# Graph network kernel, first stage: reordered instructions, one power for the scale of sup, part of x + b0 on GpSimd, addresses alike modulo 512

## The chip, the cores and the metric

The kernel runs on 1 core of one Trainium2 chip. The metric is the time of one execution on the device in microseconds; the median of 3 runs of the kernel before is 86.47 us (86.47 to 86.63).

## The reference

Two graph layers over 256 nodes with 512 features and 4096 edges (src, dst, weight). `_layernorm` has no gain or bias.

```
h  = relu(layernorm(x))                         # layer 0
adj = zeros(256, 256); adj[src, dst] = 1; adj += eye
d   = rsqrt(adj.sum(axis=1))
x   = x + d * (adj @ (d * (h @ W0))) + b0       # "sup" is h @ W0

h   = relu(layernorm(x))                        # layer 1
xn  = layernorm(h) * gamma + beta
A   = -dinv[row] * edge_weight * dinv[col], summed over edges
T0 = xn, T1 = A T0, Tk = 2 A T(k-1) - T(k-2)
out = sum over k of Tk @ cheb_W[k].T + cheb_b
x   = x + xn @ lin_W.T + lin_b + leaky_relu(out)
```

## The kernel before

The program is written out by hand, one instruction list per engine, with semaphores between them; nothing plans or reorders it, so the order of the text is the order of each queue. The 256 nodes are two halves (h or q = 0, 1) of 128 partitions. Every float32 product is made of three products of rounded parts (high times high, low times high, high times low), so most operands exist as `_hi` and `_lo`.

**Counting.** The edges are 32 chunks of 128. VectorE compares src and dst with an iota into one-hot rows (`onehot`, L411: 8 single chunks, then 6 groups of four). TensorE multiplies the one-hots (`count`, L660, two matmuls of 256 columns to a chunk), which gives the adjacency counts; VectorE makes `adj` of them (L470). Twelve matmuls on a zeroed tile `warm` (L672) run ahead of the counting; VectorE clears `warm` first (L397).

**Layer 0.** ScalarE makes the mean and u = relu(x - mean) (L310, L313), TensorE turns u (`turn`, L678), ScalarE and VectorE make `t_hi`, `t_lo`, and `w_hi[0]` (L279), `w_lo[0]` (L440) from W0. `sup` is eight matmuls each of t_hi w_hi (L708), t_lo w_hi (L708) and t_hi w_lo (L733). Between them stand four tiny matmuls for the degree (L724). ScalarE copies the degree to `deg0` (L327); GpSimd raises the variance (`rs`, L257) and the degree (`dn`, L260) to the power -0.5; VectorE multiplies the two into `sup_scale` (L478), with which ScalarE makes `sup_hi` (L334) and VectorE `sup_lo` (L482). The aggregation (L763) is eight matmuls in the order sup_hi[0], sup_lo[0], sup_hi[1], sup_lo[1], two each. VectorE adds b0 to both halves of x (`add_bias`, L451) and makes `x1` (L492).

**The weighted adjacency.** `weighted(first, chunks)` (L749) takes two matmuls of 512 columns to a chunk: stationary `src_r`, a copy of the src one-hots that GpSimd's queue loads in six groups (8, 8, 4, 4, 4, 4 chunks; `src_group`, L243; from chunk 16 on a group waits for ring places to come free), moving `wdst_r`, the dst one-hots times the high and the low part of the edge weight (ScalarE L303, VectorE L427; `LOW_BY_ACT` says whose chunk a low part is). Its chunks are independent work that TensorE does where layer steps would leave it waiting: 12 chunks behind the aggregation, then the transposes of xn, 2 chunks, `z_first(1)` (eight matmuls t_hi w_hi), 2 chunks, `z_second(1)` (t_lo w_hi, which waits for both `t_lo` of L534), `z_low(1)`, all of slot 2, and the last 16 chunks.

**Layer 1.** The layer norms of x1 (L496 to L514), the transposes, `t_hi` and `t32` with gamma and beta (ScalarE L359, VectorE L524), `t_lo` (L534); then five weight matrices and the linear one, each with its high and low part, and four steps `propagate` (L827) with the Chebyshev matrix `p_hi`, `p_lo`. The high part of the first of these matrices, `w_hi[1]`, is loaded by a casting DMA of GpSimd's queue (`cast_high(1)`, L247), behind the two first loads of src_r and ahead of the third.

SBUF tensors lie one behind the other in the order of their declarations; small pads set where the next ones begin.

Of the kernel before, what the change touches and what calls it, by code (L numbers as in the profile page):

```python
# [29 lines left out]
P = 128  # L30
# [10 lines left out]
SRC_RING = 16  # L41
LOW_BY_ACT = [0, 1, 2, 3, 8, 9, 10, 11, 12, 13]

# [17 lines left out]
def build(nc, x, edges, edge_w, w0, wt, cols, rows, out):  # L61
    ctx = ExitStack()
    with ctx:
# [3 lines left out]
        def sem(name):  # L67
# [19 lines left out]
        iota = sb("iota", [P, N], BF16)  # L87
        warm = sb("warm", [P, N], BF16)
        eye = sb("eye", [P, P + N], F32)
# [18 lines left out]
        deg0 = sb("deg0", [P, NH], F32)  # L108
        dn = sb("dn", [P, NH], F32)
        sup_scale = sb("sup_scale", [P, NH], F32)  # L110
        degw = sb("degw", [P, NH], F32)
# [6 lines left out]

        sb("pad_edges", [P, 8], F32)
        edge_mem = ExitStack()  # L120
# [45 lines left out]
        edges_cast, ew_hi_made, ew_ready = sem("edges_cast"), sem("ew_hi_made"), sem("ew_ready")  # L166
        warm_made = sem("warm_made")
        onehots = sem("onehots")
# [5 lines left out]
            "stats_made", "mv_made", "u_made", "ve_made", "rs_made", "eps1_made"))  # L174
        xb_made = sem("xb_made")
        mean_made, sq_made = sem("mean_made"), sem("sq_made")
# [49 lines left out]
        def _(pool):  # L226
# [28 lines left out]
            pool.wait_ge(half_made, 1)  # L255
            pool.wait_ge(ve_made, 1)
            nc.gpsimd.tensor_tensor(rs[:, 0], ve[:, 0], half_neg[:], ALU.pow).then_inc(rs_made, 1)  # L257

            pool.wait_ge(deg_copied, 1)
            nc.gpsimd.tensor_tensor(dn[:], deg0[:], half_neg[:], ALU.pow).then_inc(dn_made, 1)  # L260

            cast_high(1)
            src_group(2)
# [10 lines left out]
        def _(act):  # L274
# [22 lines left out]
            def wdst(part, chunks):  # L297

                scale, made = ((ew_hi[:].bitcast(F32), wdst_hi), (ew_lo[:], wdst_lo_act))[part]
                act.wait_ge(ew_ready, 1)  # L300
                for c in chunks:
                    act.wait_ge(onehots, c + 1)
                    nc.scalar.activation(wdst_r[:, c, part], onehot[:, c // QUAD, 1, c % QUAD], ACT.Copy,  # L303
                                         scale=scale[:, c:c + 1]).then_inc(made, 1)
# [3 lines left out]
            for h in range(NH):  # L308
                act.wait_ge(in_x[h], 16)
                nc.scalar.activation(scratch[:], x_sb[:, h], ACT.Copy, scale=-1.0 / D,  # L310
                                     accum_out=x_nmean[:, h:h + 1]).then_inc(mean_made, 1)
                act.wait_ge(mean_made, h + 1)
                nc.scalar.activation(u[:, h], x_sb[:, h], ACT.Relu, bias=x_nmean[:, h:h + 1]).then_inc(u_made, 1)  # L313
            high_of_w0(0)
            for i in range(2):
# [4 lines left out]
            for h in range(NH):  # L320
                nc.scalar.activation(scratch[:], x_sb[:, h], ACT.Square, bias=x_nmean[:, h:h + 1],
                                     accum_out=x_sq[:, h:h + 1]).then_inc(sq_made, 1)
                act.wait_ge(sq_made, h + 1)
            wdst(0, range(4))
            wdst(1, range(2))
            act.wait_ge(deg_done, 1)
            nc.scalar.activation(deg0[:], deg_ps[:, 0:2 * NH].rearrange("p (h t) -> p h t", t=2)[:, :, 0],  # L327
                                 ACT.Copy).then_inc(deg_copied, 1)
            wdst(1, range(2, 4))
            wdst(0, range(4, 8))  # L330
            for h in range(NH):
# [3 lines left out]
                                     scale=sup_scale[:, h:h + 1]).then_inc(suphi_made, 1)  # L335
            for c in (8, 9):
                wdst(0, range(c, c + 1))
                wdst(1, range(c, c + 1))
            wdst(0, range(10, 11))

            act.wait_ge(mean1_made, 1)
            nc.scalar.activation(u[:, 0], x1[:, 0], ACT.Relu, bias=x1_nmean[:, 0:1]).then_inc(u1_made_act, 1)
            for h in range(NH):
                act.wait_ge(mean1_made, h + 1)
                if h:
                    act.wait_ge(sq1_made, h)
                nc.scalar.activation(scratch[:], x1[:, h], ACT.Square, bias=x1_nmean[:, h:h + 1],
                                     accum_out=x1_sq[:, h:h + 1]).then_inc(sq1_made, 1)
            wdst(1, range(10, 11))
            for c in (11, 12, 13):  # L350
                wdst(1, range(c, c + 1))
                wdst(0, range(c, c + 1))

            act.wait_ge(in_cols, 16)
# [12 lines left out]

            wdst(0, range(14, 18))
            high(2)
# [26 lines left out]
        def _(dve):  # L396
            nc.vector.memset(warm[:], 0.0).then_inc(warm_made, 1)  # L397
            dve.wait_ge(iota_made, 1)
# [76 lines left out]
            low(0, 1)  # L475
            dve.wait_ge(rs_made, 1)
            dve.wait_ge(dn_made, 1)
            nc.vector.tensor_tensor(sup_scale[:], dn[:], rs[:, 0], ALU.mult).then_inc(sscale_made, 1)  # L478
            wdst_low(4, 4)
            for h in range(NH):  # L480
                dve.wait_ge(suphi_made, h + 1)
                nc.vector.scalar_tensor_tensor(out=sup_lo[:, h], in0=sup_ps[h][:], scalar=sup_scale[:, h:h + 1],  # L482
                                               in1=sup_hi[:, h].bitcast(F32), op0=ALU.mult,
                                               op1=ALU.subtract).then_inc(suplo_made, 1)
            add_bias(1)


            dve.wait_ge(dn_made, 1)
            for h in range(NH):
                dve.wait_ge(agg_done, h + 1)  # L490
                dve.wait_ge(xb_made, h + 1)
                nc.vector.scalar_tensor_tensor(out=x1[:, h], in0=agg_ps[h][:], scalar=dn[:, h:h + 1],  # L492
# [19 lines left out]
            for h in range(NH):  # L512
                dve.wait_ge(rs_made, 2)
                nc.vector.tensor_scalar(u[:, h], u[:, h], mv[:, h, 0:1], rs[:, 1, h:h + 1],  # L514
                                        ALU.subtract, ALU.mult).then_inc(xn_made, 1)

            wdst_low(14, 2)

            dve.wait_ge(in_cols, 16)
# [46 lines left out]
            low(2, 1)  # L566
            wdst_low(16, 4)
            wdst_low(20, 4)
# [88 lines left out]
        def _(pe):  # L657
# [11 lines left out]

            pe.wait_ge(warm_made, 1)  # L670
            for _ in range(WARM_MATMULS):
                nc.tensor.matmul(aw_ps[0][:, 0:N], warm[:, 0:P], warm[:], start=True, stop=True)  # L672

# [12 lines left out]
            turn(1, u_made, turned)  # L686
            count(12, 12)

# [25 lines left out]

            pe.wait_ge(thi_made, 2)
            pe.wait_ge(whi_made, PIECE)
            times_weight(sup_ps, 0, 0, [(0, 0)], True, False)
            count(24, 8).then_inc(counted, 1)
            times_weight(sup_ps, 0, 1, [(0, 0)], True, False)
            pe.wait_ge(adj_made, NH)  # L720
# [5 lines left out]
            mm.then_inc(deg_done, 1)  # L726
            pe.wait_ge(tlo_made, 2)
            for h in range(NH):
                times_weight(sup_ps, 0, h, [(1, 0)], False, False)
            for h in range(NH):  # L730
# [28 lines left out]
            for q in range(NH):  # L759
                for part, made, tile in ((0, suphi_made, sup_hi), (1, suplo_made, sup_lo)):  # L760
                    pe.wait_ge(made, q + 1)
                    for h in range(NH):
# [4 lines left out]

            weighted(0, 12)
            pe.wait_ge(tlo_made, 2)
            for h in range(NH):  # L770
                turn(h, xn_made, xturned)
            weighted(12, 2)

# [68 lines left out]
            z_first(1, z_ps[4])  # L842
            weighted(14, 2)
            z_second(1, z_ps[4])
            z_low(1, z_ps[4], y_done)
            z_high(2, z_ps[3])
            z_low(2, z_ps[3])
            weighted(16, 16)
            z_high(3, z_ps[2])
# [44 lines left out]
```

## Time and profile before

| | us |
|---|---|
| median of 3 runs | 86.47 |
| the profiled execution | 86.51 |
| its span, first to last instruction | 84.7 |
| TensorE (PE) busy | 81.1 (96%) |
| weight loads (PEld) busy | 65.3 |
| VectorE (DVE) busy | 65.9 (78%) |
| ScalarE (ACT) busy | 48.1 |
| GpSimd (POOL) busy | 9.7 |

The profiled execution spends 1.8 us outside its span. Times in the profile are microseconds from the start of the span unless marked ns; L440 is line 440 of the kernel. Matmuls are pipelined: the distance between the starts of two matmuls is what one costs, while its printed length (392 ns for 512 columns) is longer.

### The profile page before, as it was taken

Reading aid. Unit: us, or ns where it says so; the run is one execution under the profiler, and the core shown is the slowest. Engines: PE = TensorE matmul, PEld = TensorE weight load, DVE = VectorE, ACT = ScalarE, POOL = GpSimd, SP = SyncE. Lnnn points to the kernel's source line nnn. Section 1 sums busy time; section 2 is a strip of 40 time slices with the busy share of each in tenths; the row PEclk is TensorE's granted clock in tenths of the full one; section 3 lists DMA queues with packets and bytes.
Section 4 is the critical chain, followed back from the end, with each engine's and each line's share of the span. In section 5 each row is a group of like instructions: output and inputs, shape, how many; then the busy total and the mean of one; then the engine's idle time right before and its main releaser. Section 6 shows DMA issues by size and latency. Waiting matters only on the chain.

```text
span 84.7 us, 1182 instructions
## 1 busy us (share of the span) xinstructions
PE 81.1 (96%) x398; PEld 65.3 (77%) x398; DVE 65.9 (78%) x113; ACT 48.1 (57%) x92; POOL 9.7 (11%) x20
## 2 busy tenths in 40 slices
PE   5999999999999999999999999999999999999970
PEld 3679877784887788888888888888788888888960
DVE  3799998997995899999999057690587598796670
ACT  6194999778799799999900190740545220220400
POOL 6100333440026202000000030000000000000000
PEclk9999999999999999999999999999999999999999
DMA  0885189999999972999600860003910000000033
GB/s 15 255 263 228 19 165 334 397 402 398 393 389 421 426 261 87 225 376 313 249 5 7 250 239 0 0 0 77 374 44 8 0 0 0 0 0 0 0 124 124
DMA packets 6805, 14.54 MB, mean 172 GB/s; under 512 B 784, under 2 KB 1040, under 8 KB 6800
## 3 DMA queue, kind: packets, MB, share of 16 engines
q1 hardware_dynamic: 5152, 9.23, 34.9%
q0 software_dynamic: 1648, 5.24, 17.8%
q8 instruction: 3, 0.05, 0.2%
q14 instruction: 2, 0.02, 0.1%
HBM read 9.75 MB, written 0.52 MB: 121 GB/s over the span
## 4 chain that ended last, share of the span: by engine, by line
PE 96%; DVE 1%; issue 0%
PE bank L708 30%; PE bank L749 17%; PE bank L827 13%; PE bank L797 11%; PE bank L660 10%; PE bank L815 3%; PE bank L672 3%; PE bank L763 3%; PE bank L678 2%; PE bank L733 2%; PE bank L724 1%; DVE res L654 1%; PE bank L837 0%; DVE warm L397 0%
## 5 line engine op out<-in xcount | busy, mean ns | idle before, releaser
L440 DVE TENSOR_TENSOR w_lo<-raw,w_hi 128x1024 fp32r<-128x1024 f32 x14 | 16.4, 1218 | 0.0
L749 PE MATMUL bank<-wdst_r,src_r 128*128 128x512 f32 x64 | 15.4, 392 | 0.0
L303 ACT ACTIVATE wdst_r<-onehot,ew_hi 128x256 fp32r<-128x256 bf16 x32 | 13.9, 500 | 0.0
L749 PEld LDWEIGHTS bank<-wdst_r,src_r 128*128 128x128 f32 x64 | 11.9, 188 | 2.5
L708 PE MATMUL bank<-w_hi,t_hi 128*128 128x512 f32 x52 | 13.5, 397 | 0.0
L708 PE MATMUL bank<-w_hi,t_lo 128*128 128x512 f32 x52 | 13.2, 394 | 0.0
L708 PEld LDWEIGHTS bank<-w_hi,t_lo 128*128 128x128 f32 x52 | 9.7, 188 | 2.2
L708 PEld LDWEIGHTS bank<-w_hi,t_hi 128*128 128x128 f32 x52 | 9.5, 188 | 2.2 <-issue 0.3
L295 ACT ACTIVATE w_hi<-raw 128x1024 fp32r<-128x1024 f32 x10 | 10.0, 1052 | 1.2 <-DMA raw<-wt 1.2
L797 PE MATMUL bank<-w_lo,t_hi 128*128 128x512 f32 x40 | 10.0, 391 | 0.0
L411 DVE TENSOR_TENSOR onehot<-iota,ed 128x512 bf16<-128x512 bf16 (+1 forms) x14 | 9.8, 762 | 0.0
L660 PE MATMUL bank<-onehot 128*128 128x256 bf16 x64 | 9.0, 300 | 0.0
L797 PEld LDWEIGHTS bank<-w_lo,t_hi 128*128 128x128 f32 x40 | 7.4, 188 | 1.6
L660 PEld LDWEIGHTS bank<-onehot 128*128 128x128 bf16 x64 | 6.7, 107 | 1.8 <-issue 0.3
L427 DVE TENSOR_TENSOR wdst_r<-onehot,ew_lo 128x1024 fp32r<-128x1024 bf16 (+1 forms) x6 | 6.5, 1126 | 0.0
L243 POOL DMA_DIRECT2D src_r<-onehot x6 | 3.9, 654 | 18.2 <-PE bank L749 10.7
L303 ACT ACTIVATE wdst_r<-onehot,ew_lo 128x256 fp32r<-128x256 bf16 x10 | 4.7, 496 | 0.0
L388 ACT ACTIVATE b_hi<-b_mem 128x512 fp32r<-128x512 f32 x2 | 1.3, 633 | 5.2 <-DVE b_mem L548 5.2
L376 ACT ACTIVATE a_lo<-bank 128x256 f32<-128x256 f32 x2 | 0.7, 382 | 6.0 <-PE bank L749 6.0
L672 PE MATMUL bank<-warm 128*128 128x256 bf16 x12 | 2.7, 415 | 1.1 <-DVE warm L397 1.1
L393 ACT ACTIVATE leaky<-act_out 128x512 f32<-128x512 f32 x2 | 1.3, 632 | 4.2 <-DVE act_out L635 4.2
L366 ACT ACTIVATE b_mem<-bank 128x512 f32<-128x512 f32 x2 | 1.2, 600 | 4.3 <-PE bank L827 4.3
(114 smaller groups left out, 109.9 us busy)
## 6 DMA issues: line engine op xcount, KB each, us to landing
raw<-wt SPq DMA_DIRECT2D x6, 1024.0 KB, 6.2
src_r<-onehot POOLq DMA_DIRECT2D x2, 1024.0 KB, 10.1
src_r<-onehot POOLq DMA_DIRECT2D x4, 512.0 KB, 5.2
raw<-w SPq DMA_DIRECT2D x2, 512.0 KB, 5.8
w_hi<-wt POOLq DMA_DIRECT2D x1, 1024.0 KB, 10.4
x_sb<-x SPq DMA_DIRECT2D x2, 256.0 KB, 2.9
row_bias<-rows SPq DMA_DIRECT2D x1, 512.0 KB, 12.2
row_bias<-rows SPq DMA_DIRECT2D x1, 256.0 KB, 2.7
```

The lines of the kernel that those rows point to most:

```text
L243: pool.dma_start(src_r[:, at:at + count].rearrange("p (g c) n -> p g c n", c=QUAD), onehot[:, first // QUAD:(first + count) // QUAD, 0]).t ...
L295: nc.scalar.activation(w_hi[slot][:, part], raw[:, s % RAW, part], ACT.Copy).then_inc(whi_made, 1)
L303: nc.scalar.activation(wdst_r[:, c, part], onehot[:, c // QUAD, 1, c % QUAD], ACT.Copy, scale=scale[:, c:c + 1]).then_inc(made, 1)
L411: return nc.vector.tensor_tensor(rows_out.rearrange("p r (m t) -> p r m t", t=2), nodes, ends.unsqueeze(2).broadcast_to(pairs), ALU.is_equal)
L427: nc.vector.tensor_tensor(wdst_r[:, chunks, 1], onehot[:, first // QUAD, 1, at:at + count], ew_lo[:, chunks].unsqueeze(2).broadcast_to([P, ...
L440: nc.vector.tensor_tensor(w_lo[slot][:, part], raw[:, s % RAW, part], w_hi[slot][:, part].bitcast(F32), ALU.subtract).then_inc(wlo_made, 1)
L660: mm = nc.tensor.matmul(count_ps[q][:, 0:N], onehot[:, c // QUAD, 1, c % QUAD, q * P:(q + 1) * P], onehot[:, c // QUAD, 0, c % QUAD], star ...
L672: nc.tensor.matmul(aw_ps[0][:, 0:N], warm[:, 0:P], warm[:], start=True, stop=True)
L708: mm = nc.tensor.matmul(ps[h][:], (t_hi, t_lo)[a][:, c, h * P:(h + 1) * P], (w_hi, w_lo)[w][slot][:, c], start=first and n == 0 and j == 0 ...
L749: mm = nc.tensor.matmul(aw_ps[m][:], src_r[:, c % SRC_RING, m * P:(m + 1) * P], wdst_r[:, c].rearrange("p t n -> p (t n)"), start=c == 0, ...
L797: mm = nc.tensor.matmul(ps[h][:], t_hi[:, c, h * P:(h + 1) * P], w_lo[slot][:, c], start=False, stop=done is not None and c == DC - 1)
L827: mm = nc.tensor.matmul(z_ps[k][h][:], pt[:, m, h * P:(h + 1) * P], bt[:, m], start=False, stop=n == 2 and m == NH - 1)
```

## The change

- **TensorE's start.** `warm` and its clearing are gone. The twelve first matmuls read the constant 1.0 that the program's preamble writes.
- **TensorE's order in the first stage.** Counting goes 6, 6, 8 chunks, then the first half (c = 0, 1) of t_hi w_hi for both h, then 12 chunks, then the second half. The waits become one for each half of `t_hi`, `w_hi`, `t_lo`.
- **The scale of sup.** ScalarE multiplies degree and variance straight from PSUM into `deg_var` (two instructions), GpSimd raises that once to -0.5 and has `sup_scale`; `rs[:, 0]` and VectorE's product are gone. `dn` is made as before, after it.
- **The aggregation.** Chunk 0 of `weighted` stands between sup_hi[0] and sup_lo[0]. Afterwards the chunks go 13, transposes, 2, `z_first(1)`, 1, `z_second(1)`, ..., 15, where they went 12, 2, 2, 16.
- **x + b0.** The half h = 1 is GpSimd's, behind `dn` and ahead of `cast_high(1)`.
- **wdst.** ScalarE makes chunks 0 and 1 ahead of W0's high part, and the high parts of chunks 14 to 16 ahead of `t_hi`; the low parts of chunks 8 and 9 and of chunk 16 (earlier) are VectorE's.
- **Addresses.** `warm` goes (512 bytes), `deg_var` comes, and the pad ahead of `onehot` grows from 32 to 448 bytes.

```diff
-LOW_BY_ACT = [0, 1, 2, 3, 8, 9, 10, 11, 12, 13]
+LOW_BY_ACT = [0, 1, 2, 3, 10, 11, 12, 13]
...
-        warm = sb("warm", [P, N], BF16)
...
+        deg_var = sb("deg_var", [P, NH], F32)
...
-        sb("pad_edges", [P, 8], F32)
+        sb("pad_edges", [P, 112], F32)
...
             pool.wait_ge(half_made, 1)
-            pool.wait_ge(ve_made, 1)
-            nc.gpsimd.tensor_tensor(rs[:, 0], ve[:, 0], half_neg[:], ALU.pow).then_inc(rs_made, 1)
+            pool.wait_ge(degvar_made, NH)
+            nc.gpsimd.tensor_tensor(sup_scale[:], deg_var[:], half_neg[:], ALU.pow).then_inc(sscale_made, 1)
 
             pool.wait_ge(deg_copied, 1)
             nc.gpsimd.tensor_tensor(dn[:], deg0[:], half_neg[:], ALU.pow).then_inc(dn_made, 1)
 
+            pool.wait_ge(in_bias0, 16)
+            pool.wait_ge(sq_made, NH)
+            nc.gpsimd.tensor_tensor(x_sb[:, 1], x_sb[:, 1], row_bias[:, 0], ALU.add).then_inc(xb_made_pool, 1)
             cast_high(1)
...
+            wdst(0, range(2))
             high_of_w0(0)
...
-            wdst(0, range(4))
-            wdst(1, range(2))
+            wdst(0, range(2, 4))
+            wdst(1, range(4))
             act.wait_ge(deg_done, 1)
+            act.wait_ge(ve_made, 1)
+            for h in range(NH):
+                nc.scalar.activation(deg_var[:, h:h + 1], deg_ps[:, 2 * h:2 * h + 1], ACT.Copy,
+                                     scale=ve[:, 0, h:h + 1]).then_inc(degvar_made, 1)
             nc.scalar.activation(deg0[:], ...
-            wdst(1, range(2, 4))
...
+            wdst(0, range(14, 17))
...
-            wdst(0, range(14, 18))
+            wdst(0, range(17, 18))
...
-            nc.vector.memset(warm[:], 0.0).then_inc(warm_made, 1)
...
-            dve.wait_ge(rs_made, 1)
-            dve.wait_ge(dn_made, 1)
-            nc.vector.tensor_tensor(sup_scale[:], dn[:], rs[:, 0], ALU.mult).then_inc(sscale_made, 1)
             wdst_low(4, 4)
...
-            add_bias(1)
+            wdst_low(8, 2)
...
             wdst_low(14, 2)
+            wdst_low(16, 1)
...
-            pe.wait_ge(warm_made, 1)
+            one_p, one_n = (nc.const_aps.tensor(1.0, (P, width), BF16) for width in (P, N))
             for _ in range(WARM_MATMULS):
-                nc.tensor.matmul(aw_ps[0][:, 0:N], warm[:, 0:P], warm[:], start=True, stop=True)
+                nc.tensor.matmul(aw_ps[0][:, 0:N], one_p, one_n, start=True, stop=True)
...
-            count(12, 12)
+            count(12, 8)
...
+            w0_t_high(0)
+            count(20, 12).then_inc(counted, 1)
+            w0_t_high(1)
             pe.wait_ge(adj_made, NH)
...
-            pe.wait_ge(tlo_made, 2)
-            for h in range(NH):
-                times_weight(sup_ps, 0, h, [(1, 0)], False, False)
+            w0_t_low(0)
+            w0_t_low(1)
...
+                    if (q, part) == (0, 1):
+                        weighted(0, 1)
...
-            weighted(0, 12)
+            weighted(1, 13)
...
-            weighted(12, 2)
+            weighted(14, 2)
...
-            weighted(14, 2)
+            weighted(16, 1)
...
-            weighted(16, 16)
+            weighted(17, 15)
```

## Rows read from the trace of the kernel before

**Rows 1.** The chain in order of time (start us, us, engine, tile, line, count).

```profile
0.83 0.18 DVE warm L397
...
3.79 2.56 PE bank L660 x12
...
6.99 1.31 PE bank L660 x12
...
35.81 3.63 PE bank L708 x16
...
54.35 3.73 PE bank L708 x16
58.08 2.80 PE bank L827 x12
```

**Rows 2.** Timeline (start us, us, engine, line, operation; [idle before, releaser]), first stage until sup.

```profile
10.37 0.77 PEld L660 LDWEIGHTS bank<-onehot 128*128 128x128 bf16 x8 [0.17 <-DVE onehot L411]
...
15.04 0.52 PEld L724 LDWEIGHTS bank<-ones_r,adj 128*128 128x128 f32 x4 [0.42 <-DVE adj L470]
...
15.50 2.35 DVE L440 TENSOR_TENSOR w_lo<-raw,w_hi 128x1024 fp32r<-128x1024 f32 x2
...
17.58 1.98 PE L733 MATMUL bank<-w_lo,t_hi 128*128 128x512 f32 x8
...
18.75 0.69 ACT L334 ACTIVATE sup_hi<-bank,sup_scale 128x512 fp32r<-128x512 f32 x1 [0.48 <-PE bank L733]
```

**Rows 3.** Timeline of GpSimd (POOL) alone.

```profile
1.69 0.51 POOL L232 TENSOR_SCALAR_AFFINE_SELECT eye<-eye 128x384 f32<-128x384 f32 x1
...
9.81 1.58 POOL L243 DMA_DIRECT2D src_r<-onehot  x2 [7.47 <-DMA raw<-w]
12.88 0.72 POOL L257 TENSOR_TENSOR rs<-ve,half_neg 128x2 f32<-128x2 f32 x1 [1.48 <-DVE ve L464]
15.93 1.34 POOL L260 TENSOR_TENSOR dn<-deg,half_neg 128x2 f32<-128x2 f32 x1 [2.33 <-ACT deg L327]
17.21 0.78 POOL L247 DMA_DIRECT2D w_hi<-wt  x1
24.08 0.55 POOL L243 DMA_DIRECT2D src_r<-onehot  x1 [6.09 <-PE bank L749]
```

**Rows 4.** Timeline, the aggregation and the weighted chunks behind it.

```profile
19.58 0.70 PE L763 MATMUL bank<-sup_hi,adj 128*128 128x512 f32 x2
...
20.27 0.73 PE L763 MATMUL bank<-sup_lo,adj 128*128 128x512 f32 x2
...
21.77 5.64 PE L749 MATMUL bank<-wdst_r,src_r 128*128 128x512 f32 x24
...
26.58 1.00 DVE L514 TENSOR_SCALAR u<-u,mv,rs 128x512 f32<-128x512 f32 x2 [0.83 <-POOL rs L265]
```

**Rows 5.** Line L243, first two loads of src_r, issued 9.81 to 10.7: landing.

```profile
DMA to landing us min/median/max: 8.1/10.1/12.1
```

**Rows 6.** Timeline, from the transposes of xn to the first use of t_lo.

```profile
27.27 1.06 PE L678 MATMUL bank<-eye,u 128*128 128x128 f32 x8
...
29.14 2.08 PE L708 MATMUL bank<-w_hi,t_hi 128*128 128x512 f32 x8
...
30.44 1.29 DVE L534 TENSOR_TENSOR t_lo<-t,t_hi 128x512 fp32r<-128x512 f32 x2
...
31.05 1.08 PE L749 MATMUL bank<-wdst_r,src_r 128*128 128x512 f32 x4
...
31.79 1.77 PEld L708 LDWEIGHTS bank<-w_hi,t_lo 128*128 128x128 f32 x8
```

**Rows 7.** Line L247, the load of w_hi issued at 17.21: landing.

```profile
DMA to landing us min/median/max: 10.4/10.4/10.4
```

**Rows 8.** Line L243, the load issued at 32.43: landing.

```profile
DMA to landing us min/median/max: 2.8/2.8/2.8
```

**Rows 9.** Line L243, the third load of src_r, issued at 24.08: landing.

```profile
DMA to landing us min/median/max: 6.5/6.5/6.5
```

More of the change, by code:

```diff
@@ L174, in build @@
             "stats_made", "mv_made", "u_made", "ve_made", "rs_made", "eps1_made"))
-        xb_made = sem("xb_made")
+        degvar_made = sem("degvar_made")
+        xb_made, xb_made_pool = sem("xb_made"), sem("xb_made_pool")
         mean_made, sq_made = sem("mean_made"), sem("sq_made")
@@ L299, in wdst @@
                 scale, made = ((ew_hi[:].bitcast(F32), wdst_hi), (ew_lo[:], wdst_lo_act))[part]
-                act.wait_ge(ew_ready, 1)
+                act.wait_ge((ew_hi_made, ew_ready)[part], 1)
                 for c in chunks:
@@ L335, in _ @@
                                      scale=sup_scale[:, h:h + 1]).then_inc(suphi_made, 1)
[L336 to L339, printed above, removed]
+            wdst(0, range(8, 11))
+            wdst(1, range(10, 11))
+            wdst(0, range(11, 12))
+            wdst(1, range(11, 12))
             act.wait_ge(mean1_made, 1)
@@ L348, in _ @@
                                      accum_out=x1_sq[:, h:h + 1]).then_inc(sq1_made, 1)
-            wdst(1, range(10, 11))
-            for c in (11, 12, 13):
+            for c in (12, 13):
                 wdst(1, range(c, c + 1))
                 wdst(0, range(c, c + 1))
+            wdst(0, range(14, 17))
             act.wait_ge(in_cols, 16)
@@ L475, in _ @@
             low(0, 1)
-            dve.wait_ge(rs_made, 1)
-            dve.wait_ge(dn_made, 1)
-            nc.vector.tensor_tensor(sup_scale[:], dn[:], rs[:, 0], ALU.mult).then_inc(sscale_made, 1)
             wdst_low(4, 4)
             for h in range(NH):
+                dve.wait_ge(sscale_made, 1)
                 dve.wait_ge(suphi_made, h + 1)
@@ L490, in _ @@
                 dve.wait_ge(agg_done, h + 1)
-                dve.wait_ge(xb_made, h + 1)
+                dve.wait_ge((xb_made, xb_made_pool)[h], 1)
                 nc.vector.scalar_tensor_tensor(out=x1[:, h], in0=agg_ps[h][:], scalar=dn[:, h:h + 1],
@@ L512, in _ @@
             for h in range(NH):
-                dve.wait_ge(rs_made, 2)
+                dve.wait_ge(rs_made, 1)
                 nc.vector.tensor_scalar(u[:, h], u[:, h], mv[:, h, 0:1], rs[:, 1, h:h + 1],
@@ L566, in _ @@
             low(2, 1)
-            wdst_low(16, 4)
+            wdst_low(17, 3)
             wdst_low(20, 4)
@@ L712, in times_weight, with w0_high, w0_t_high, w0_t_low @@
                 return mm
[L715 to L719, printed above, removed]
+            def w0_high(t, p):
+                for h in range(NH):
+                    for c in range(p * PC, (p + 1) * PC):
+                        mm = nc.tensor.matmul(sup_ps[h][:], t[:, c, h * P:(h + 1) * P], w_hi[0][:, c],
+                                              start=t is t_hi and c == 0, stop=False)
+                return mm
+            def w0_t_high(p):
+                pe.wait_ge(thi_made, p + 1)
+                pe.wait_ge(whi_made, p + 1)
+                w0_high(t_hi, p)
+            def w0_t_low(p):
+                pe.wait_ge(tlo_made, p + 1)
+                w0_high(t_lo, p)
+            w0_t_high(0)
+            count(20, 12).then_inc(counted, 1)
+            w0_t_high(1)
             pe.wait_ge(adj_made, NH)
```

1 line of the change is left out of this document (removed).

## The prediction

> **What bounds the kernel now.** I read the chain that ended last first, by line and in order of time. TensorE's pieces fill it: apart from some issue time, the clearing of `warm` ahead of the first matmul and the last addition, nothing else is on it. So a gain must be either a gap between matmuls or a matmul that costs less, and an edit on another engine is worth something only where a matmul stands still for it. The second view is the timeline, read by the distance between starts. Dense float32 work costs 3.63 / 16 = 0.227 us to a matmul of 512 columns [rows 1]. [...]
>
> By this measure there is little to take. The gaps all lie ahead of 32 us: the wait for `warm`, small waits around the counting and `adj`, some around the aggregation. From then on TensorE is dense for 50 us.
>
> **The start.** TensorE begins at 1.05, released by VectorE's clearing, which began at 0.83 [rows 1]. The constant is written in the preamble, so the first matmul can start near 0.83: 0.22 earlier. [...] I take the middle, 0.16. [...]
>
> **Counting.** Weight loads wait 0.17 for the one-hots of chunk 20 [rows 2]. With 8 instead of 12 chunks ahead of the t_hi w_hi block, that chunk's one-hots are there in time; the loads run ahead of the matmuls, so these felt only a part of the 0.17. I take 0.05. The block itself needs ScalarE's first half of `t_hi`, ready before TensorE comes to it. ScalarE's two new wdst instructions ahead of W0's high part fall into its idle time before W0 has landed, and cost nothing. Sum at the end of counting: 0.21.
>
> **Degree, t_lo, w_lo.** `adj` follows the counting on VectorE, so the degree comes 0.21 earlier. TensorE now starts t_lo w_hi with the first half of `t_lo` and needn't wait for the second; before, the load at 15.63 followed the degree's at 15.04 by 0.59 for four loads of 0.13 [rows 2], so about 0.1 to 0.15 is saved there. It is worth nothing: `w_lo` ends on VectorE at 15.50 + 2.35 = 17.85, and the third t_hi w_lo matmul, the first that needs its second half, starts at 17.58 + 2 x 0.227 = 18.03 [rows 2]. It had 0.18 us in hand, nearly all of which the weight load ahead of it takes. TensorE can be earlier there only by what VectorE is earlier, 0.21. Carried on: 0.21.
>
> **The scale of sup.** On ScalarE two tiny instructions more, ahead of work that leaves it idle for 0.48 until the end of sup [rows 2]; two wdst moved ahead of the degree make up for them. On GpSimd the single power stands where `dn` was: started at 15.93, done at 17.27 [rows 3], some 0.2 earlier by the counting and 0.15 later by the extra ScalarE instructions. ScalarE needs it at 18.75 - 0.21 = 18.54. So the removed power and the removed product bring nothing, and there is 1.2 us of cover. VectorE loses 0.15 us that hid nothing.
>
> **The aggregation.** Eight matmuls should take 8 x 0.227 = 1.82; their starts cover 19.58 to 21.77 = 2.19 [rows 4]. Of the 0.37 too much, 0.24 lies between 19.58 and 20.27 (0.69 for two matmuls, 0.45 dense), 0.13 behind. About 0.1 of it is the late second matmul behind a fresh start, which stays: the first sup_hi pair still waits for ScalarE. A weighted chunk between (0.46) covers the wait for `sup_lo[0]`, and `sup_hi[1]`, `sup_lo[1]` then come in time as well. Saved: 0.27. The chunk's own inputs are there: the first load of src_r lands 8.1 us after 9.81, at 17.9 [rows 3, 5]. Its parts of wdst are made before the degree. The aggregation ends when it did before (0.46 more work, 0.27 less waiting, 0.21 earlier), so x1 and the second layer norm keep their times; wdst_low(8, 2) takes VectorE the same time as the add_bias(1) that it replaces. Carried on: 0.48.
>
> **What is given back.** Before, the transposes of xn start at 27.27, and the second xn is ready at 26.58 + 1.00 = 27.58 [rows 4, 6], so 12 chunks just covered the layer norm. Now 14 are done by then, at 27.27 + 2 x 0.46 - 0.48 = 27.71. From the transposes a chain runs over `t_hi`, `t32` and `t_lo` (ends 30.44 + 1.29 = 31.73) to the load at 31.79 [rows 6]: 4.52 us, and nothing in the change makes it shorter. TensorE's own work in it was 1.87 (turns and two chunks) + 1.91 (`z_first`) + 0.92 (two chunks) = 4.70, so it was just covered. Now only one chunk stands ahead of `z_second`: 4.24. The difference, 0.28, becomes a wait, and the second matmul behind it comes 0.1 late: 0.38 lost. **Left of the reordering: 0.48 - 0.38 = 0.10 us.** Two chunks too many stand ahead of the transposes, and one too few behind.
>
> **Moved DMA issues.** GpSimd's queue now has the second power and an addition of 128x512 ahead of `cast_high(1)` and the third load of src_r. The nearest row is 0.51 for one input of 384 [rows 3]: 0.68 for 512 and one input, 1.36 if two inputs cost double. The power took 1.34 beside VectorE's `w_lo` and 0.72 alone [rows 3], so each of the three can be stretched by about 0.6. VectorE's `w_lo` ends near 17.6 and wdst_low(4, 4) near 18.85: I put `dn` at 18.3, the addition at 18.85 to 20.2, and the cast's issue at 20.2 instead of 17.21. [...] The 3 us later issue costs nothing as long as the queue is busy anyway: the second load of src_r lands at 10.7 + 12.1 = 22.8 [rows 5], and the cast lands at 17.21 + 10.4 = 27.6 [rows 3, 7], 4.8 us behind it though issued long before. An issue at 20.2 is ready in time (a load of half the size lands in 2.8 on an emptier queue [rows 8], so the issue itself costs some 1.5). TensorE needs the cast at 29.14 + 0.92 - 0.48 = 29.58.
>
> **Addresses.** [...] Pairs of unlike place take 3.73 / 16 = 0.2331 (slot 2 with t) and 2.80 / 12 = 0.2333 (p with sup), where slot 0 with t takes 0.227 [rows 1]. There are 72 such matmuls, 28 of them in these two rows, which lose 0.18; the other 44 lie between 0.227 and 0.233, which adds 0 to 0.28. So the change brings 0 (place isn't the cause: some alike pairs also show 0.229 to 0.231) to 0.46. I take 0.2, close to what the two rows show.
>
> **Sum.** 0.10 + 0.20 = 0.30 us less than the profiled 86.51, which stood 0.04 above the median of 86.47: 86.21, or 86.17 as a median. I say 86.15.
>
> **Rivals.**
> - *All given back, no help from addresses.* The t_lo wait is full, the clock gives 0.11, the spacing stays at 0.233: 86.47 - 0.05 = 86.4. For it: no row shows that place is the cause. 0.20.
> - *Everything works.* Clock 0.22, addresses 0.45: 0.15 + 0.45 = 0.60 less, 85.85. For it: steady 0.2331 over 16 matmuls in a row. 0.12.
> - *The queue slips (slower).* If GpSimd's addition is held up and the cast is issued behind about 22.3, the queue runs empty and all that follows in it lands later by d. The third load of src_r landed at 24.08 + 6.5 = 30.6 [rows 3, 9]; chunk 16, which needs it, now stands ahead of `z_second`. It must have landed by about 31.6 to be hidden under the t_lo wait, so d over 1.0 counts in full. With an issue at 23, d is 1.7 and the cost 0.7: 86.15 + 0.7 = 86.85. Against it: 2 us of cover. 0.13.
> - *The single power is held up (slower).* [...] 0.05. [...]
>
> **How the numbers follow.** Forecast 0.50 (85.95 to 86.35), rivals 0.20, 0.12, 0.13, 0.05. About 0.2%, 0.17 us, is what a measurement of this kernel can tell from no change, so faster means below 86.30. Faster: 0.47 + 0.12 + 0.05 = 0.64; same 0.20; slower 0.16. The range runs from 85.75 to 86.8: it leaves out the last rival, half of the slipped queue, and a corner of the good case.
>
> **What would show it.** First matmul near 0.83; one-hot matmuls still 0.213 apart at first. Load for the third t_hi w_lo released by VectorE. No gap inside the aggregation behind its first pair. Transposes near 27.7 with 14 chunks done. A wait of about 0.3 at the first t_lo w_hi of slot 1, released by `t_lo`. Cast landing before 29.6. L708 of slot 2 and L827 with sup at 0.227 instead of 0.233. I am wrong if that wait isn't there, if the addition on GpSimd takes over 2 us, or if the later half changes by more than 0.46.

## The result, and the profile after

| | before | after |
|---|---|---|
| median, us | 86.48 (7 runs, 86.46 to 86.97) | 86.07 (7 runs, 85.86 to 86.29) |
| profiled execution | 86.51 | 85.86 |
| its span | 84.7 | 84.1 |
| TensorE busy | 81.1 | 80.2 |

The ratio is 0.994, with a 95% interval of 0.9914 to 0.9965: 0.41 us less, and the interval lies clear of the 0.2% that can't be told from no change. The prediction said 86.15 (85.75 to 86.8). The profiled execution lost 0.65, more than the medians; the experiments on the load of src_r show one reason. The ratios, here and below, leave out slow runs, those over 1.5% above the fastest of their kernel (three of the twelve of a2_chunk_moved); the medians leave out none.

The chain in order of time of the kernel after (start us, us, engine, tile, line, count); the edits shift lines by up to 21, so L708 is now L711 and L827 is L848:

```profile
2.85 2.77 DVE onehot L417 x8
...
5.72 1.14 DVE onehot L417
...
31.41 0.70 DVE t_lo L537
...
32.15 2.11 PE bank L711 x8
...
36.11 3.63 PE bank L711 x16
...
54.15 3.63 PE bank L711 x16
57.77 2.72 PE bank L848 x12
...
78.62 2.88 PE bank L836 x24
```

Up to 32 us this chain leaves TensorE twice: for the one-hots, and from 27.57 to 32.15 for VectorE's work from the last low parts of wdst to `t_lo` (31.41). Two numbers split the gain. The first x16 group starts at 36.11, before at 35.81 [rows 1], but with one more weighted chunk done (2 x 0.227 = 0.45): the reordering has left 0.15. From there to the last group of 24 it is 78.62 - 36.11 = 42.51; the same stretch took 43.46 before (35.81 to 79.27), 43.01 without that chunk: the addresses have brought 0.50. The groups of [rows 1] that took 3.73 and 2.80 now take 3.63 and 2.72, so each matmul costs 0.227.

Timeline of the kernel after, the first stage (start us, us, engine, line, operation; [idle before, releaser], where "issue" means that the profile shows nothing the engine waited for):

```profile
9.27 0.77 PEld L663 LDWEIGHTS bank<-onehot 128*128 128x128 bf16 x8 [0.29 <-DVE onehot L417]
...
13.65 1.17 PE L722 MATMUL bank<-w_hi,t_hi 128*128 128x512 f32 x4
...
14.81 0.52 PEld L744 LDWEIGHTS bank<-ones_r,adj 128*128 128x128 f32 x4 [0.44 <-DVE adj L476]
...
16.03 1.05 POOL L257 TENSOR_TENSOR sup_scale<-deg_var,half_neg 128x2 f32<-128x2 f32 x1 [4.63 <-ACT deg_var L333]
...
17.68 1.24 PEld L752 LDWEIGHTS bank<-w_lo,t_hi 128*128 128x128 f32 x6 [0.28 <-DVE w_lo L446]
...
18.15 1.76 POOL L264 TENSOR_TENSOR x_sb<-x_sb,row_bias 128x512 f32<-128x512 f32 x1
18.52 0.69 ACT L341 ACTIVATE sup_hi<-bank,sup_scale 128x512 fp32r<-128x512 f32 x1 [1.00 <-PE bank L752]
...
19.36 0.70 PE L784 MATMUL bank<-sup_hi,adj 128*128 128x512 f32 x2
...
19.86 0.80 POOL L247 DMA_DIRECT2D w_hi<-wt  x1
19.89 0.63 PE L768 MATMUL bank<-wdst_r,src_r 128*128 128x512 f32 x2
...
20.92 0.68 DVE L433 TENSOR_TENSOR wdst_r<-onehot,ew_lo 128x512 fp32r<-128x512 bf16 x1
...
21.76 6.07 PE L768 MATMUL bank<-wdst_r,src_r 128*128 128x512 f32 x26
...
27.67 1.03 PE L681 MATMUL bank<-eye,u 128*128 128x128 f32 x8
...
28.79 1.02 ACT L366 ACTIVATE t_hi<-bank,col_gb 128x256 fp32r<-128x256 f32 x2 [0.89 <-issue]
28.80 1.00 DVE L527 TENSOR_SCALAR t_hi<-bank,col_gb 128x256 fp32r<-128x256 f32 x2 [0.30 <-issue]
...
31.43 0.62 PE L768 MATMUL bank<-wdst_r,src_r 128*128 128x512 f32 x2
...
32.15 1.69 PEld L711 LDWEIGHTS bank<-w_hi,t_lo 128*128 128x128 f32 x8 [0.54 <-DVE t_lo L537]
```

The degree (14.81) is 0.23 earlier than in [rows 2], the aggregation (19.36) 0.22 earlier than in [rows 4]. In the aggregation only the matmul behind the fresh start is late (19.36 to 19.89 is 0.53 for two); from 19.89 to 21.76 there are eight at 0.234. The weighted chunks behind it start 0.01 earlier than in [rows 4], with one chunk already done. GpSimd's addition took 1.76 and the cast was issued at 19.86. Then 13 chunks, the transposes at 27.67, and the wait at 32.15: `t_lo` had the loads idle for 0.54, and TensorE itself stood from 31.43 + 2 x 0.227 = 31.88, 0.27.

### The profile page after: what moved, and what is told of

Its sections match the earlier page's. It is cut to its first block, busy times and chain, and to the rows that moved or that the text cites. A ratio compares the mean times of both kernels' runs of the same rounds, so it can differ in the third digit from the quotient of the medians.

```text
span 84.1 us, 1184 instructions
## 1 busy us (share of the span) xinstructions
PE 80.2 (95%) x398; PEld 64.0 (76%) x398; DVE 65.6 (78%) x112; ACT 47.7 (57%) x92; POOL 11.7 (14%) x21
## 4 chain that ended last, share of the span: by engine, by line
PE 83%; DVE 10%; DMA 2%; issue 1%; DVEq 0%
PE bank L711 23%; PE bank L768 15%; PE bank L848 13%; PE bank L818 11%; PE bank L663 7%; DVE onehot L417 5%; PE bank L722 5%; PE bank L836 3%; PE bank L784 2%; PE bank L752 2%; DMA ed_i<-edges 2%; DVE t_hi L527 1%; DVE wdst_r L433 1%; DVE t L527 1%; DVE t_lo L537 1%
## 5 line engine op out<-in xcount | busy, mean ns | idle before, releaser
L711 PE MATMUL bank<-w_hi,t_lo 128*128 128x512 f32 x44 | 11.1, 392 | 0.1
L711 PE MATMUL bank<-w_hi,t_hi 128*128 128x512 f32 x44 | 11.1, 392 | 0.0
L711 PEld LDWEIGHTS bank<-w_hi,t_lo 128*128 128x128 f32 x44 | 8.2, 188 | 2.2 <-DVE t_lo L537 0.5
L711 PEld LDWEIGHTS bank<-w_hi,t_hi 128*128 128x128 f32 x44 | 8.2, 188 | 2.0 <-issue 0.3
L663 PE MATMUL bank<-onehot 128*128 128x256 bf16 x64 | 8.6, 282 | 0.2 <-DVE onehot L417 0.2
L663 PEld LDWEIGHTS bank<-onehot 128*128 128x128 bf16 x64 | 5.8, 99 | 2.7 <-DVE onehot L417 1.7
L433 DVE TENSOR_TENSOR wdst_r<-onehot,ew_lo 128x1024 fp32r<-128x1024 bf16 (+3 forms) x8 | 7.3, 950 | 0.0
L243 POOL DMA_DIRECT2D src_r<-onehot x6 | 4.0, 673 | 12.6 <-DMA raw<-w 7.5
L306 ACT ACTIVATE wdst_r<-onehot,ew_lo 128x256 fp32r<-128x256 bf16 x8 | 3.7, 495 | 0.0
L675 PE MATMUL bank<-const-bfloat16-1.0 128*128 128x256 bf16 x12 | 2.7, 417 | 0.8 <-PEq L909 0.8
```

The source lines that it names most:

```text
L243: pool.dma_start(src_r[:, at:at + count].rearrange("p (g c) n -> p g c n", c=QUAD), onehot[:, first // QUAD:(first + count) // QUAD, 0]).t ...
L433: nc.vector.tensor_tensor(wdst_r[:, chunks, 1], onehot[:, first // QUAD, 1, at:at + count], ew_lo[:, chunks].unsqueeze(2).broadcast_to([P, ...
L663: mm = nc.tensor.matmul(count_ps[q][:, 0:N], onehot[:, c // QUAD, 1, c % QUAD, q * P:(q + 1) * P], onehot[:, c // QUAD, 0, c % QUAD], star ...
L711: mm = nc.tensor.matmul(ps[h][:], (t_hi, t_lo)[a][:, c, h * P:(h + 1) * P], (w_hi, w_lo)[w][slot][:, c], start=first and n == 0 and j == 0 ...
```

## The experiments

### Run to run, and the place of the tensors

`a0_after` is the kernel after once more, measured together with a1, b1 and a2 (the kernel before beside them: 86.51, 35 runs, 86.37 to 87.67).

> The changed kernel once more, as the yardstick for the runs beside it on the same chip. [...] If the moment of the clock's rise varies from execution to execution, this profile will show another one than 4.2, and the time lies between 85.86 and 86.29 as in the seven runs; if it follows the first matmul, it will be 4.2 again.

Measured: 86.25 (12 runs, 85.83 to 86.98), ratio 0.9959 [0.9926, 0.9992]. The gain is there again, smaller, and its runs spread over 1.15 us.

`a1_unlike64` moves everything from `onehot` on by 64 bytes and leaves the instructions alone:

```diff
-        sb("pad_edges", [P, 112], F32)
+        sb("pad_edges", [P, 128], F32)
```

> The changed kernel with the pad ahead of onehot 64 bytes longer, so that everything from onehot on begins 64 bytes further modulo 512 than t, w of slots 0 and 1, and sup; nothing else differs. Theory (place): pairs of unlike place cost up to 0.006 us more each, as before: L711 of slot 2 and L848 with sup at 0.233, the second half 0.35 to 0.46 us longer, time 0.4 above the changed kernel beside it. Rival (timing): the spacing before was a leftover of how the queues met, not of place: second half at 0.227, time equal within 0.1.

Measured: 86.41 (12 runs, 86.15 to 87.25), ratio 0.9995 [0.9968, 1.0022]. Its chain:

```profile
36.20 3.63 PE bank L711 x16
...
54.29 3.73 PE bank L711 x16
58.02 2.80 PE bank L848 x12
...
79.21 2.88 PE bank L836 x24
```

The two groups are back at 3.73 and 2.80 (3.63 and 2.72 after), and the stretch from the first x16 group to the last 24 takes 79.21 - 36.20 = 43.01, 0.50 more than the 42.51 of the kernel after. The time shows less of it than the expected 0.4: the shortest times differ by 0.32 (86.15 and 85.83), the medians by 0.16, and the intervals of the two ratios overlap. By their times alone a0 and a1 can't be told apart. The profiled stretch shows the place: a0 has 3.63 and 2.72 in these groups and 78.67 - 36.16 = 42.51 for the stretch, a1 has 43.01, and the 64 bytes are all that the two kernels differ in.

`b1_before_alike` does that part alone to the kernel before: both pads go, and a tensor of 8 bytes is declared ahead of `t32`, so that, by the author's estimate of the layout, the operands stand to each other as in the kernel after. No trace prints an address; what the runs show is which groups take 3.73 and 2.80 and which 3.63 and 2.72.

```diff
-        sb("pad_front", [P, 8], F32)
...
-        sb("pad_edges", [P, 8], F32)
...
+        dinv_m2 = sb("dinv_m2", [P, NH], F32)
         t32 = sb("t32"
```

> The kernel before with dinv_m2 declared where pad_front was, and both pads gone, so that onehot and all behind it begin at the same place modulo 512 as t, w and sup; instructions and order are those of before. Theory (place): the part of the change that the addresses make, alone: second half at 0.227, 0.35 to 0.46 us below the kernel before, about 86.05. Rival (timing): no difference from before, 86.45.

Measured: 86.19 (12 runs, 86.07 to 86.89), ratio 0.9952 [0.9916, 0.9987]. Its chain:

```profile
36.17 3.63 PE bank L706 x16
...
54.64 3.63 PE bank L706 x16
58.26 2.72 PE bank L825 x12
...
79.12 2.88 PE bank L813 x24
```

36.17 to 79.12 is 42.95, 0.51 less than the 43.46 of before. The first x16 group came 0.36 later here than before (36.17 against 35.81; ScalarE began `w_hi` from W0 at 8.39 instead of 7.99), so only a part shows in the time of this execution. In the medians measured together the addresses alone brought 0.32 and the whole change 0.26. So the 0.15 that the reordering leaves in the profile doesn't show in these medians, and the next runs look for where other executions lose it.

Two more sizes ask what counts. `a7_alike128` moves all operands together by 64 bytes, `a8_unlike256` moves those behind the pad by 256 against the others.

```diff
-        sb("pad_front", [P, 8], F32)
+        sb("pad_front", [P, 24], F32)
```

> The changed kernel with the pad ahead of t32 64 bytes longer, so that t, w, sup and onehot and all behind it are moved together and stay alike modulo 512, 64 bytes further than in the change. If only the difference of the two operands' places counts: 0.227 between matmuls in all of the second half. If the place itself counts: something else, such as 0.229 to 0.233.

```diff
-        sb("pad_edges", [P, 112], F32)
+        sb("pad_edges", [P, 176], F32)
```

> The changed kernel with the pad ahead of onehot 256 bytes longer, so that the two groups lie half of 512 apart. If any difference modulo 512 costs, L711 of slot 2 and L848 with sup at 0.229 to 0.233 as with 64 bytes, perhaps more; if it is a matter of the low bits (modulo 256 or less, where the two are alike again), 0.227.

Measured: a7 85.86 (4 runs, 85.8 to 86.75), 0.9936 [0.9879, 0.9994]; a8 85.83 (4 runs, 85.81 to 85.85), 0.9908 [0.9871, 0.9944]. The chain of a8:

```profile
54.12 3.63 PE bank L711 x16
57.75 2.72 PE bank L848 x12
```

Both keep 3.63 and 2.72, and the stretch from the first x16 group to the last 24 takes 42.52 in both (36.10 to 78.62, 36.09 to 78.61). Measured against the kernel after (42.51), then, 64 bytes on all operands changed nothing, 64 bytes on those from `onehot` on cost up to 0.0066 us a matmul (in these two groups; other groups of a1 lie between), and 256 bytes on the same ones cost nothing. Whether 128 costs something wasn't tried.

### The chunk in the aggregation, and the load it reads

`a2_chunk_moved` takes one chunk from ahead of the transposes and puts it between `z_first` and `z_second`, where the prediction found one too few.

```diff
-            weighted(1, 13)
+            weighted(1, 12)
...
-            weighted(14, 2)
+            weighted(13, 2)
...
-            weighted(16, 1)
+            weighted(15, 2)
```

> The changed kernel with one weighted chunk moved from ahead of the transposes of xn to ahead of z_second(1): 1 + 12 chunks, transposes, 2, z_first, 2, z_second, 15. Theory: the transposes start 0.45 earlier, the chain over t_lo too, and TensorE has 0.46 more work in it: the wait of 0.27 and the late second matmul of 0.11 go, nothing else becomes late (xn is ready at 27.1 and 27.6), so 0.3 to 0.38 below the changed kernel. Rival: the second xn (27.6) or the load of chunk 16 comes too late and takes the gain: less than 0.15.

Measured: 85.95 (12 runs, 85.46 to 87.01), ratio 0.9909 [0.9879, 0.9939]: 0.30 below a0 in the medians (0.36 without the three that the ratio leaves out) and 0.37 in the shortest times. But its profiled execution took 86.28, and this row of its timeline says where it went:

```profile
20.52 0.30 PEld L768 LDWEIGHTS bank<-wdst_r,src_r 128*128 128x128 f32 x2 [0.85 <-DMA src_r<-onehot]
20.52 0.73 PE L768 MATMUL bank<-wdst_r,src_r 128*128 128x512 f32 x2 [0.42 <-DMA src_r<-onehot]
```

Chunk 0 waited for the first load of src_r: it began at 20.52 instead of 19.92, and its second matmul came 0.1 late. It landed 10.7 us after its issue here, 9.0 in the kernel after, 9.4 in a0, 8.1 before [rows 5], 10.5 in a6 below, each time issued near 9.8: so between 17.9 and 20.4, where the chunk's weight load wants it at 19.66. Of the twelve profiled executions that load eight chunks at once, three have it later than that (a2, a6, b1). `a6_chunk_behind` takes the chunk out of the aggregation:

```diff
-                    if (q, part) == (0, 1):
-                        weighted(0, 1)
...
-            weighted(1, 13)
+            weighted(0, 14)
```

> The changed kernel without the chunk inside the aggregation: all 14 behind it, everything else the same. By the profile the two waits for sup_lo[0] and sup_hi[1] come back, 0.27 us; nothing depends on the first load any more. Theory (landing): the profile's span is 0.25 to 0.3 longer than that of an undisturbed changed kernel, 86.15 to 86.2, but the spread is narrow and the median is no worse than that of the changed kernel on the same chip. Rival (clock): the median is 0.27 above the changed kernel's, with its spread.

Measured: 86.18 (12 runs, 86.13 to 86.47), ratio 0.9963 [0.9948, 0.9978]. Its shortest time is 0.30 above a0's, which is what the chunk hides; but its median is 0.07 below a0's (0.11 above that of the first seven runs of the kernel after), and the spread is 0.34 instead of 1.15. `c1_split_load` keeps the chunk and makes the load small instead: the first eight chunks come in two loads of four.

```diff
-SRC_GROUPS = [(0, 8), (8, 8), ...
+SRC_GROUPS = [(0, 4), (4, 4), (8, 8), ...
...
             src_group(0)
             src_group(1)
+            src_group(2)
...
             cast_high(1)
-            src_group(2)
+            src_group(3)
```

> The changed kernel with the first load of src_r (8 chunks) issued as two of 4 chunks; nothing else differs. Theory (landing): chunk 0 now stands inside the aggregation, TensorE comes to it near 19.7, and the first load lands somewhere between 18.8 and 20.5 from one execution to the next (9.0, 9.4, 9.2, 10.7 us after its issue in four profiles, 8.1 before the change); where it is late, TensorE waits up to 0.85 us, and this makes the spread of the changed kernel (85.83 to 86.98) and lifts its median. Half the bytes land some 2 us earlier, so no wait in any execution: median near 85.9, spread as narrow as before's. Rival (clock): the spread is that of the moment at which the clock rises (4.2 to 6.7 us), and the split changes neither: 86.2, same spread.

Measured: 85.91 (6 runs, 85.76 to 86.14), ratio 0.9931 [0.9909, 0.9953]. Line L243 of c1, the three loads issued 9.4 to 10.6:

```profile
DMA to landing us min/median/max: 5.0/8.1/11.2
```

The first lands after 5.0 us, 5 us ahead of need; the spread is 0.38, and the median comes near the shortest time of a0. c1, a5 and a6 were measured together, and there the comparison is clean: with the small load the chunk in the aggregation is worth 0.27 (85.91 against 86.18, with one run of c1 as long as the shortest of a6). Against the kernel after itself (86.07 and 86.25) the interval of c1 overlaps. That the late load lifts the median of the kernel after is inferred from this and from the three landings, not measured in its own runs; it can't be the only cause of long executions, as b1, without the chunk, spreads over 0.82 too. `c2_split_and_moved` joins this with the order of a2:

> Both repairs together: the first load split (4 + 4 chunks) and one weighted chunk moved from ahead of the transposes to ahead of z_second(1). If both waits are real and separate, 0.3 to 0.38 below the split alone: 85.5 to 85.6, and below both kernels. If one covers the other, as the split alone.

Measured: **85.56** (6 runs, 85.41 to 86.05), ratio 0.9896 [0.9872, 0.9921]. It beats both kernels, 0.5 below the kernel after, and five of its six runs are shorter than all of c1, which was measured with it. Its timeline between the two steps of slot 1:

```profile
27.19 1.06 PE L682 MATMUL bank<-eye,u 128*128 128x128 f32 x8
...
30.37 1.29 DVE L538 TENSOR_TENSOR t_lo<-t,t_hi 128x512 fp32r<-128x512 f32 x2
...
30.94 1.07 PE L769 MATMUL bank<-wdst_r,src_r 128*128 128x512 f32 x4
...
31.72 1.45 PEld L712 LDWEIGHTS bank<-w_hi,t_lo 128*128 128x128 f32 x7
```

Two chunks stand between (x4), and the loads for `t_lo` follow without idle time, where the kernel after had 0.54.

### GpSimd's queue

`a5_late_cast` puts two more additions of 128x512, into a spare tile, ahead of `cast_high(1)`.

```diff
+            for i in range(2):
+                nc.gpsimd.tensor_tensor(spare[:, i], row_bias[:, 0], row_bias[:, 0], ALU.add)
             cast_high(1)
```

> The changed kernel with two more additions of 128x512 on GpSimd (to a spare tile that nothing reads) behind its half of x + b0, so that the cast load of w_hi[1] and the third load of src_r are issued some 3.5 us later (23.4 for the cast instead of 19.9). The prediction's slow rival put the limit at an issue near 22.3. If that is right the queue runs empty for 2 to 3 us, the cast lands near 30 to 31 and z_first(1) waits for it: 0.5 to 2 us slower than the changed kernel. If the queue has more cover than thought, equal within 0.2.

Measured: 86.37 (10 runs, 85.96 to 87.22), ratio 0.9997 [0.9963, 1.003]; a0 had 86.25, and the shortest times are 0.13 apart. Its timeline:

```profile
19.84 2.03 POOL L267 TENSOR_TENSOR spare<-row_bias 128x512 f32<-128x512 f32 x2
...
20.87 1.55 DVE L436 TENSOR_TENSOR wdst_r<-onehot,ew_lo 128x512 fp32r<-128x512 bf16 x1
...
21.83 0.80 POOL L248 DMA_DIRECT2D w_hi<-wt  x1
...
26.37 0.71 POOL L271 TENSOR_TENSOR rs<-ve,half_neg 128x2 f32<-128x2 f32 x1 [2.28 <-DVE ve L516]
...
27.90 1.03 PE L684 MATMUL bank<-eye,u 128*128 128x128 f32 x8
...
30.10 2.09 PE L714 MATMUL bank<-w_hi,t_hi 128*128 128x512 f32 x8
```

The additions took 2.03 for both, so the issue came 2 us later where 3.5 was expected, at 21.83; the cast landed 8.2 behind it, at 30.03, and `z_first` began at 30.10, 0.37 late (29.50 - 27.67 = 1.83 behind the transposes in the kernel after). The wait for `t_lo` hid that. The limit of 22.3 wasn't reached, so this run doesn't test the queue running empty. It shows another cost: VectorE's low parts took 1.55 beside the additions, 0.68 in the kernel after (20.92), the layer norm's power came at 26.37 instead of 25.82, and the transposes 0.23 later.

### The start, and the split wait

`d1_warm_tile` and `d2_one_wait_t` build on a6, whose narrow spread lets small costs show; the two were measured together. The first brings back a cleared tile (in the space of `x1`) with its wait:

```diff
+        warm = x1[:, 0, 0:P].bitcast(BF16)
...
+            nc.vector.memset(warm, 0.0).then_inc(warm_made, 1)
...
+            pe.wait_ge(warm_made, 1)
```

> On the version with the chunk behind the aggregation (a6_chunk_behind, whose times are narrow: 86.13 to 86.47, median 86.18): the first twelve matmuls read a cleared tile again and wait for VectorE's clearing, as before the change (the tile lies in x1, which nothing uses yet). Theory: TensorE starts 0.28 later (1.06 instead of 0.78). If the clock rises at a moment of its own, whatever TensorE did (4.2 to 6.8 us in the profiles so far), the end of counting is bound by TensorE only where the rise is late and by the one-hots where it is early: 0.05 to 0.15 slower, 86.25 to 86.35. If the rise follows the first matmul: 0.25 slower in every execution. Rival: nothing, as the one-hots end the counting anyway.

Measured: 86.7 (12 runs, 86.53 to 86.9), ratio 1.0017 [0.9998, 1.0035]: 0.52 above a6, 0.40 in the shortest times, and 0.44 above d2, with all twelve runs above all of d2. That is more than the 0.27 by which the first matmul moved (1.05 instead of 0.78). And in its profiled execution nothing comes from the start: the second half of t_hi w_hi begins at 13.62, in a6 at 13.61. Its timeline:

```profile
12.97 0.17 DVE L473 TENSOR_SCALAR ve<-x_sq 128x2 f32<-128x2 f32 x1 [0.37 <-ACT scratch L327]
...
13.62 1.17 PE L725 MATMUL bank<-w_hi,t_hi 128*128 128x512 f32 x4
...
29.35 1.02 ACT L368 ACTIVATE t_hi<-bank,col_gb 128x256 fp32r<-128x256 f32 x2 [1.35 <-issue]
29.79 0.99 DVE L530 TENSOR_SCALAR t_hi<-bank,col_gb 128x256 fp32r<-128x256 f32 x2 [1.19 <-issue]
...
33.14 0.99 PEld L714 LDWEIGHTS bank<-w_hi,t_lo 128*128 128x128 f32 x5 [0.84 <-DVE t_lo L540]
```

VectorE's `ve` waited 0.37 for ScalarE's squares, which stand behind the work on W0, and W0 had landed 0.4 later (`w_hi` from 8.42, in a6 from 7.99). `adj`, the degree and the rest followed 0.28 later. Then VectorE began `t_hi` 0.44 behind ScalarE, where in a6, in d2 (29.27 and 29.28) and in the kernel after (28.79 and 28.80) both begin together; the wait for `t_lo` grew with it. The row names only "issue" for it. d2, the run below, where W0 was late too (8.33) and only the wait for `t_lo` of layer 0 differs besides, splits the difference: the aggregation begins at 19.52 there and at 19.58 in d1, the first x16 group at 36.60 and 37.08. So in these two executions 0.06 comes from all that stands ahead of the aggregation, the start included, and 0.42 from behind it, where `t_hi` is late, and their sum is near the 0.44 of the medians. Why `t_hi` is late is open; no run tested it.

The second joins the waits of the t_lo block as before:

```diff
+            pe.wait_ge(tlo_made, 2)
             w0_t_low(0)
             w0_t_low(1)
```

> On the same version: t_lo w_hi waits once for both halves of t_lo, as before the change. The prediction's step says that the split wait is worth nothing, because w_lo on VectorE is next late: 86.18 within 0.05, with the gap of about 0.1 moved from the third t_hi w_lo matmul to the first t_lo one. Rival: the split wait is worth the 0.14 by which the first t_lo matmul comes earlier: 86.3.

Measured: 86.26 (12 runs, 86.04 to 86.42), ratio 0.9956 [0.9938, 0.9974], 0.08 above a6 with overlapping runs: no cost that can be told from none. From the first `adj` to the aggregation it took 5.36 (14.16 to 19.52), in a6 5.35 (13.97 to 19.32). This execution shows one thing more:

```profile
30.36 2.08 PE L711 MATMUL bank<-w_hi,t_hi 128*128 128x512 f32 x8 [0.25 <-ACT t_hi L366]
```

The row names `t_hi`, but `z_first` began 1.09 behind the start of `t_hi` here and 0.71 behind it in a6 (29.07 to 29.78). The cast load of `w_hi[1]`, issued at 20.01, landed 10.3 later, at 30.31, so this wait of 0.38 is read as the load's. The wait for `t_lo` hid it.

## Why the prediction held, and where it didn't

**What bounds it.** Held: TensorE is dense from 32.15 on (busy 49.20 of the 49.20 us from 32.2 to 81.4), and each change of the time is a gap or a matmul's price.

**The start.** First matmul at 0.78, predicted 0.83. At the start twelve matmuls of 256 columns took 2.56 us and later twelve took 1.31 [rows 1], 0.213 and 0.109 each; the recorded texts call this step in the pace the clock's rise. That the clock makes it is the author's reading: the pages of before, after, a0, a1, a6 and d1 print full speed for the granted clock in all 40 slices. The step doesn't follow the first matmul. Line L663 early and a little later in the kernel after, and in a0, the same kernel (duration ns min/median/max, first and last start):

```profile
L663 PE MATMUL bank<-onehot x4: 391/408/421, 3.3 to 3.9; 128*128 128x256 bf16 x4
...
L663 PE MATMUL bank<-onehot x8: 272/273/287, 4.2 to 5.1; 128*128 128x256 bf16 x8
```

```profile
L663 PE MATMUL bank<-onehot x11: 397/421/421, 3.4 to 5.5; 128*128 128x256 bf16 x11
```

At about 4.2 us the matmuls fall from some 410 to 273 ns in one execution; in the other they are still at 421 at 5.5. The first matmul came at 0.78 and 0.77, at 1.05 before. The step, read by the same rows, came at 4.2 (after), 5.8 (a0), 6.7 (a1), 6.4 (a6), 6.6 (before) and 4.6 (d1, first matmul 1.05). No run shows the 0.16 that the sum takes for the start, nor the 0.11 and 0.22 that the rivals take for the clock: what the runs show is a first matmul 0.27 earlier and a step at a time of its own.

What follows for the counting is a mechanism that the step lacked. Where the step comes late, the chain runs through TensorE back to the first matmul, as in a1 and a6. The chain of a6:

```profile
0.78 2.72 PE bank L675 x12
3.50 2.56 PE bank L663 x12
...
8.49 1.79 PE bank L663 x16
```

Where it comes early, TensorE catches up with VectorE and waits for one-hots: in the chain after, these fill 2.85 to 6.86, and the weight loads wait again at 9.27 (0.29). From there both are dense. The second half of t_hi w_hi starts at 13.65 (after), 13.61 (a6), 13.62 (d1), 13.72 (a0) and 13.74 (a1), against 13.87 before. So the 0.21 forecast for the end of counting came out as 0.13 to 0.26, but not by the two terms of the sum. In d1, with the start as late as before, it is 0.25 all the same, from the new order and an early step. In a1, with the early start and a step as late as before's, both together give 0.13. How much the earlier start alone is worth with a late step, no pair of runs shows.

**Degree, t_lo, w_lo.** Held: the loads at 17.68 wait 0.28 for `w_lo`, and d2 shows the split wait worth nothing that can be told. From the first `adj` (14.23 before, 14.01 after) to the aggregation it is 5.35 in both kernels, so this stretch passed on the gain of the counting and nothing else.

**The scale of sup.** Held: the single power took 1.05 (16.03 to 17.08), so it wasn't held up as in the last rival, and ScalarE took it at 18.52.

**The aggregation.** The saving is there when the load is: 21.76 - 19.36 = 2.40 with the chunk, 21.77 - 19.58 = 2.19 and 0.46 for it before, 0.25 saved for 0.27. The step that failed is "The chunk's own inputs are there: the first load of src_r lands 8.1 us after 9.81, at 17.9". That was one landing of one execution; across the twelve profiled executions with this load it landed between 17.2 and 20.4. In a2 that cost 0.6 + 0.1. This is a term that the sum lacked. With the small load the chunk brings 0.27 (a6 to c1), as forecast, and the median is 0.16 below the kernel after and 0.34 below a0, with overlapping intervals.

**What is given back.** Held closest: transposes 27.67 (predicted 27.71), wait at `t_lo` 0.27 + 0.11 (0.28 + 0.1), 0.15 left of the reordering (0.10); a2 and c2 take the 0.38 back by placing the chunk where the prediction found it missing.

**Moved issues.** The addition took 1.76. The author's estimate splits it into 1.0, as each of the two of a5, within the 0.68 to 1.36 of the prediction, and 0.76 for VectorE's low parts of chunks 4 to 7, which ran beside it for 0.61, until 18.76. The prediction had put its begin at 18.85, behind them; it began at 18.15, and the issue came at 19.86 (predicted 20.2). The landing slipped by 1 us to 28.56 where none was predicted; 29.5 was the need. "Ready in time" was again read from one landing: with an issue near 19.9 the cast took 8.7 to 10.3 from execution to execution, and in d2 it came 0.3 behind the need. In c2, where the need is at 29.05, it landed at 28.9: there next to no cover is left.

**Addresses.** Took 0.2, measured 0.50. The term was mis-sized: the prediction counted 0.18 for the 28 matmuls of two rows and the rest as uncertain, and the upper bound of 0.46 for 72 matmuls was short. By its own last sentence a later half that changes by more than 0.46 means that it is wrong, and on this term it is. No run shows at which offsets the tensors begin, on which the term rested; what the runs show is the effect of moving them: a1 gives 0.50 and b1 0.51 for place alone. The sum in the profiled execution is thus 0.65 instead of 0.30. In the medians some of that is missing (0.41 here, 0.26 in a0), in part, as inferred above, by late loads. The two errors have opposite signs, so the predicted 86.15 stands nearer to 86.07 than its terms do, and that is luck. Of the rivals, "everything works" (85.85) is what the profiled execution shows, though by addresses (0.50) rather than by the 0.22 that it gave the clock; neither slower rival happened.

## To carry to other kernels

Work that is put into a gap brings its own inputs with it: ask when its load lands in the worst execution, not in the profiled one, and make the first load small enough to be early. Count the independent pieces on each side of a chain of waits, and move them rather than add them; one chunk on the right side of the transposes was worth 0.3 us (a2 against a0). Where the same matmul costs 0.2267 in one place and 0.2333 in another, as in a7 and a1, compare where its two operands lie.

## What was not expected of the hardware

- Sixteen matmuls of 512 columns (t with slot 2) took 3.63 us in the kernel after and 3.73 with everything from `onehot` on moved by 64 bytes (a1); with it moved by 256 (a8), or with all operands moved by 64 (a7), they took 3.63. Over the second half the 64 bytes of a1 cost 0.50 us.
- The same load of eight chunks, issued between 9.1 and 10.3, landed after 7.8 to 10.7 us in the executions profiled here; half its size after 4.8 to 5.0.
- ScalarE began on W0, the first large load, between 7.6 (a7) and 8.4 (d1); with that at 8.3 and 8.4 (d2, d1) `adj` began 0.2 and 0.3 later than in a6.
- The addition of 128x512 on GpSimd took 1.76 when it began beside VectorE's low parts, 1.0 each in a5, where VectorE's own 0.68 became 1.55.
- The step in TensorE's pace, from 0.213 to 0.109 us for a matmul of 256 columns, came between 4.2 and 6.7 us from the start of the span, and at 4.2 and 5.8 in two executions of one kernel.
